# Gate weights of a routed expert stage: copied over the rows by DMA transfers in place of products with a selection matrix, and a third pair of PSUM banks for the expert inputs

## The chip, the cores and the metric

The kernel runs on all 8 cores of one Trainium2 chip, each with an eighth of the batch and no exchange between the cores. The metric is the device time of the slowest core, in microseconds.

## What is computed

A transformer block in float32 with 64 sequences of 128 tokens and width 128. Each sequence attends to its own context of 77 rows (16 heads of 8), and a feed-forward stage of 16 experts follows, of which each token uses 4, with a shared expert beside them. Cut to what matters:

```python
x = x + xattn(layernorm(x), ctx, ...)          # the front stage
xf = layernorm(x)
g = sigmoid(xf @ gate_w.T)                     # 16 values a token
topv, topi = top_k(g, 4)
combine = zeros_like(g).at[arange(T)[:, None], topi].add(topv / sum(topv))
hin = einsum('td,edh->eth', xf, e_win)         # 16 experts, hidden width 64
vin = einsum('td,edh->eth', xf, e_vin)
h = silu(hin) * vin * combine.T[:, :, None]    # the gate weight multiplies 64 rows alike
routed = einsum('eth,ehd->td', h, e_wout)
shared = silu(xf @ ws_in) * (xf @ vs_in) @ ws_out
x = x + shared + routed
```

## The kernel before

A core has 8 sequences. The front stage (layer norm, projections, scores, softmax, heads) runs one sequence after another. The feed-forward stage takes the sequences in two groups of 4, so 512 tokens a group. Hidden units lie on the 128 partitions and tokens on the free axis: nine tiles of 128 hidden units a group, eight of them with two experts of 64 each and one for the shared expert. A tile of a group is a piece; there are 18 pieces, 16 of them routed. In group 0 the shared tile is piece 0, in group 1 it is the last.

Each engine's instructions stand in a table (PE_ORDER, ACT_ORDER, DVE_ORDER, SP_ORDER, POOL_ORDER) of stage names with a number, and each engine works through its table in order, waiting on semaphores. A piece q goes through these stages:

- hidden (TensorE, L997 to L999): six products of 512 columns, three for the bank with hin and three for the bank with vin. Every float32 product is made of three with operands split in a high and a low part.
- tanh and gated for the first four pieces, silu for the rest (ScalarE L605 and L614, VectorE L786).
- times_value (VectorE L795 or L798): hid = ga * vin. Its end frees the vin bank.
- weights (TensorE, L1014): one product of the selection matrix pick (80 rows) with combT, the turned gate weights with a high part in rows 0 to 15 and a low part in rows 64 to 79. It writes each expert's gate weights to its 64 rows of a bank, comb_ps or exp_ps.
- weigh (VectorE, L803): hid times that bank.
- round_hidden (ScalarE L621), low (GpSimd L496, VectorE L808 for piece 17), and down (TensorE, L1030 to L1032), which adds three products to acc_ps.

The eight PSUM banks in this stage: hin_ps and vin_ps, front and back as the second pair (from piece 5 on, every other piece), comb_ps and exp_ps for the gate weights, acc_ps for the sum and score_ps for what is turned. Before the pieces of a group come the gate's stages (gate, gate_exp, gate_den to gate_comb on VectorE L742 to L773), then turn_comb (TensorE L972), comb_turned (ScalarE L601) and comb_low (VectorE L778). At the end group_sum, turn_sum, residual2 (VectorE L813) and three stores.

In the front stage SP spreads the query and key parts over rows with transfers kq<-qk_part (L403): 128 rows are read and 32 rows of 4 KB are written.

Of the kernel before, what the change touches and what calls it, by code (L numbers as in the profile page):

```python
# [65 lines left out]
LOW_AT, COMB = 64, 64 + EXPERTS  # L66
# [28 lines left out]
turn:5 score:10 turn_normal:0 score:11 shifted:5 project_out:0 project:5 turn_max:2 attend:1 project_v:5 score:12
score:13 turn_heads:1 shifted:6 shifted:7 turn_normal:1 score:14 score:15 shifted:8 project_out:1 turn:6 warm:0
turn_max:3 attend:2 project:6 score:16 turn_heads:2 shifted:9 shifted:10 score:17 turn_normal:2 shifted:11
project_v:6 score:18 project_out:2 score:19 attend:3 turn:7 turn_max:4 score:20 score:21 project:7 turn_heads:3
score:22 shifted:12 turn_normal:3 shifted:13 score:23 shifted:14 project_out:3 score:24 turn_max:5 attend:4 score:25
turn_ffn:0 turn_ffn:1 shifted:15 score:26 turn_ffn:2 turn_ffn:3 shifted:16 shifted:17 turn_heads:4 score:27 gate:0  # L100
turn_max:6 turn_normal:4 attend:5 score:28 shifted:18 project_out:4 turn_heads:5 score:29 shifted:19 turn_normal:5
project_v:7 score:30 project_out:5 shifted:20 score:31 hidden:0 turn_max:7 attend:6 hidden:1 shifted:21 turn_ffn:4
turn_heads:6 turn_comb:0 shifted:22 hidden:2 shifted:23 turn_normal:6 down:0 weights:1 attend:7 weights:2 hidden:3
turn_heads:7 turn_ffn:5 project_out:6 down:1 weights:3 turn_normal:7 hidden:4 project_out:7 down:2 hidden:5 hidden:6
weights:4 weights:5 turn_ffn:6 turn_ffn:7 hidden:7 gate:1 weights:6 hidden:8 hidden:9 weights:7 down:3 down:4
weights:8 hidden:10 hidden:11 hidden:12 turn_comb:1 down:5 down:6 hidden:13 weights:9 weights:10 down:7 down:8
weights:11 weights:12 hidden:14 hidden:15 weights:13 weights:14 down:9 down:10 down:11 down:12 weights:15 weights:16
hidden:16 hidden:17 turn_sum:0 down:13 down:14 down:15 down:16 down:17 turn_sum:1 turn_sum:2
"""
ACT_ORDER = """  # L110
first_turned_k:0 norm1:0 first_high_k:0 turned:0 norm1:1 high:0 turned:1 high:1 values:0 norm1:2 turned:2 norm1:3
high:2 values:1 norm1:4 values:2 norm1:5 turned:3 maxima:0 high:3 norm1:6 expo:0 values:3 expo:1 turned:4 expo:2
high:4 maxima:1 heads_out:0 values:4 norm1:7 expo:3 turned:5 heads_turned:0 expo:4 expo:5 high:5 maxima:2
heads_out:1 split_high:0 expo:6 values:5 heads_turned:1 expo:7 expo:8 turned:6 maxima:3 heads_out:2 high:6 norm2:0
expo:9 expo:10 heads_turned:2 expo:11 values:6 split_high:1 heads_out:3 turned:7 maxima:4 high:7 expo:12
heads_turned:3 expo:13 expo:14 norm2:1 maxima:5 norm2:2 heads_out:4 norm2:3 expo:15 ffn_in:0 expo:16 expo:17
gate_exp:0 maxima:6 heads_turned:4 heads_out:5 expo:18 heads_turned:5 expo:19 split_high:2 expo:20 tanh:0 maxima:7
norm2:4 round_hidden:0 tanh:1 heads_out:6 expo:21 values:7 comb_turned:0 expo:22 tanh:2 expo:23 round_hidden:1
heads_out:7 norm2:5 tanh:3 heads_turned:6 round_hidden:2 heads_turned:7 silu:4 silu:5 norm2:6 silu:6 norm2:7
ffn_in:1 silu:7 round_hidden:3 round_hidden:4 gate_exp:1 silu:8 silu:9 silu:10 round_hidden:5 round_hidden:6  # L120
round_hidden:7 round_hidden:8 comb_turned:1 silu:11 silu:12 silu:13 round_hidden:9 round_hidden:10 group_sum:0
silu:14 round_hidden:11 round_hidden:12 silu:15 round_hidden:13 round_hidden:14 round_hidden:15 silu:16 silu:17
round_hidden:16 round_hidden:17 group_sum:1 group_sum:2
"""
DVE_ORDER = """
preset:0 stats1:0 mean1:0 stats1:1 mean1:1 stats1:2 stats1:3 first_low_k:0 round_pick:0 low_qk:0 mean1:2 mean1:3
stats1:4 stats1:5 stats1:6 stats1:7 tail_values:0 low_qk:1 mean1:4 mean1:5 keys:0 mean1:6 tail_values:1 mean1:7
part_max:0 low_qk:2 part_max:1 part_max:2 tail_values:2 part_max:3 bias_rows:0 output_bias:0 low_qk:3 part_max:4
tail_values:3 part_max:5 part_max:6 part_max:7 low_qk:4 part_max:8 part_max:9 tail_values:4 one_over:0 normalise:0
part_max:10 part_max:11 residual1:0 low_qk:5 stats2:0 mean2:0 part_max:12 one_over:1 tail_values:5 normalise:1  # L130
part_max:13 part_max:14 part_max:15 residual1:1 split_low:0 stats2:1 one_over:2 low_qk:6 normalise:2 mean2:1
part_max:16 part_max:17 part_max:18 residual1:2 stats2:2 tail_values:6 part_max:19 part_max:20 part_max:21
one_over:3 normalise:3 part_max:22 low_qk:7 mean2:2 part_max:23 residual1:3 stats2:3 mean2:3 part_max:24 part_max:25
split_low:1 part_max:26 one_over:4 part_max:27 normalise:4 gate_den:0 gate_value:0 gate_top:0 part_max:28
residual1:4 one_over:5 normalise:5 part_max:29 gate_best:0 part_max:30 residual1:5 stats2:4 part_max:31 gate_rest:0
mean2:4 gate_keep:0 gated:0 times_value:0 tail_values:7 split_low:2 gate_comb:0 gated:1 times_value:1 one_over:6
comb_low:0 stats2:5 normalise:6 mean2:5 gated:2 times_value:2 weigh:1 weigh:2 gated:3 one_over:7 residual1:6
normalise:7 times_value:3 weigh:3 stats2:6 residual1:7 mean2:6 stats2:7 mean2:7 times_value:4 times_value:5
times_value:6 weigh:4 weigh:5 weigh:6 times_value:7 gate_den:1 gate_value:1 gate_top:1 times_value:8 times_value:9
gate_best:1 weigh:7 weigh:8 times_value:10 gate_rest:1 gate_keep:1 gate_comb:1 times_value:11 comb_low:1  # L140
times_value:12 weigh:9 weigh:10 times_value:13 weigh:11 weigh:12 weigh:13 times_value:14 times_value:15 weigh:14
weigh:15 times_value:16 weigh:16 times_value:17 residual2:0 low:17 residual2:1 residual2:2
# [15 lines left out]
def build(nc, x_d, ctx_d, ident_d, qkv_d, out_w_d, win_d, vin_d, wout_d, out_d):  # L158
    with ExitStack() as ctx:
# [31 lines left out]
        def unit_bank(j):  # L191
            return (score_ps, hin_ps, vin_ps)[j]
# [26 lines left out]
        def second(q):  # L219

            return q >= SECOND and q % 2 == 1

        def last_in_bank(q):

            return max((p for p in range(q) if second(p) == second(q)), default=None)
# [895 lines left out]
```

## Time and profile before

| | |
|---|---|
| time, median of 2 runs | 116.28 us (116.24 to 116.32) |
| profiled execution | 112.86 us |
| its span, slowest core | 111.1 us (cores 109.9 to 111.1) |
| TensorE busy | 103.2 us, 93% |
| ScalarE, VectorE, GpSimd busy | 76.1, 73.9, 65.4 us |
| DMA in all | 7.06 MB, mean 64 GB/s |

The busy times overlap, since the engines work beside each other. Which engine sets the pace of a stretch is seen in the busy time by stage, and what ended a wait in the chain and in the time-ordered rows. The slices of the page are 2.8 us long.

### The profile page before, as it was taken

The numbers are of one execution on the slowest core, as the hardware profiler recorded it, in microseconds if no ns is written. First come the engines' busy times: TensorE is split into PE (matmuls) and PEld (weight loads), VectorE is DVE, ScalarE is ACT, GpSimd is POOL, SyncE is SP. The second block draws the span as 40 slices with busy tenths as digits, with TensorE's granted clock in tenths as the row PEclk, the third lists the DMA queues.
The fourth block names the chain that finished last, engine by engine and source line by source line (L and its number), as shares of the span: only waits on it lengthen the run. The fifth ranks groups of instructions, "written<-read, shape, count | busy, mean of one in ns | idle before, by whom it ended". The sixth has DMA issues, their size and how long they took to land.

```text
span 111.1 us, 2406 instructions; the slowest of 8 cores (109.9 to 111.1 us)
## 1 busy us (share of the span) xinstructions
PE 103.2 (93%) x806; PEld 85.5 (77%) x806; DVE 73.9 (67%) x205; ACT 76.1 (69%) x183; POOL 65.4 (59%) x94
## 2 busy tenths in 40 slices
PE   3978999999999999999999999999999999999970
PEld 3848998889887988888877877877888868887740
DVE  5464459476578696876789995776479379275920
ACT  4133528979999899999498939468986557646420
POOL 7369239595849943869605434461922955988400
PEclk9999999999999999999999999999999999999997
DMA  2862194972626560481000000000000000000023
GB/s 82 239 181 74 47 159 112 173 147 62 188 58 169 132 139 13 117 191 52 0 0 0 6 3 0 0 0 3 0 6 0 0 0 0 0 0 0 27 68 94
DMA packets 12955, 7.06 MB, mean 64 GB/s; under 512 B 1168, under 2 KB 12944, under 8 KB 12944
## 3 DMA queue, kind: packets, MB, share of 16 engines
q1 hardware_dynamic: 12656, 6.57, 25.1%
q10 hardware_dynamic: 288, 0.36, 1.0%
q8 instruction: 6, 0.10, 0.4%
q14 instruction: 5, 0.04, 0.2%
HBM read 3.31 MB, written 0.52 MB: 35 GB/s over the span
## 4 chain that ended last, share of the span: by engine, by line
PE 69%; ACT 10%; DMA 7%; issue 4%; POOL 4%; SPq 2%; DVE 1%; DVEq 0%; POOLq 0%
PE acc_ps L834 6%; PE acc_ps L1030 4%; PE acc_ps L1032 4%; PE acc_ps L1031 4%; PE back L932 4%; DMA x_s<-in_x 4%; DMA kq<-qk_part 3%; PE score_ps L888 3%; ACT kq L568 3%; PE exp_ps L913 3%; PE comb_ps L1014 2%; POOL kz L374 2%; PE hin_ps L997 2%; PE hin_ps L999 2%; PE vin_ps L998 2%
## 5 line engine op out<-in xcount | busy, mean ns | idle before, releaser
L496 POOL TENSOR_TENSOR hid_lo<-hid,hid_hi 128x512 fp32r<-128x512 f32 x17 | 22.1, 1319 | 11.8 <-ACT hid_hi L621 11.7
L374 POOL TENSOR_TENSOR kz<-kq,ident_s 100x1024 fp32r<-100x1024 f32 (+1 forms) x14 | 18.3, 1326 | 4.8 <-DMA kq<-qk_part 4.7
L621 ACT CAST hid_hi<-hid 128x512 fp32r<-128x512 f32 x18 | 10.6, 623 | 6.1 <-DVE hid L803 6.1
L834 PE MATMUL acc_ps<-mx 128*128 128x128 f32 x58 | 12.9, 362 | 1.9 <-POOL mx L444 1.9
L693 DVE TENSOR_REDUCE mx<-score_ps 128x4 f32<-128x312 f32 x20 | 9.5, 477 | 5.0 <-PE score_ps L889 4.8
L834 PEld LDWEIGHTS acc_ps<-mx 128*128 128x128 f32 x58 | 11.2, 270 | 1.9 <-POOL mx L444 1.9
L579 ACT ACTIVATE pT<-exp_ps 128x512 f32<-128x512 f32 (+1 forms) x15 | 9.0, 598 | 1.0 <-PE exp_ps L913 0.8
L932 PE MATMUL back<-pT,vz 128*32 128x128 f32 x256 | 8.7, 275 | 0.0
L913 PE MATMUL exp_ps<-kq,kz 100*128 100x128 f32 (+1 forms) x60 | 8.5, 264 | 0.1
L803 DVE TENSOR_TENSOR hid<-hid,comb_ps 128x512 f32<-128x512 f32 x10 | 6.8, 684 | 2.3 <-PE comb_ps L1014 2.1
L487 POOL TENSOR_SCALAR ve<-mv 128x1 f32<-128x1 f32 x8 | 1.8, 229 | 10.9 <-DVE mv L732 10.6
L932 PEld LDWEIGHTS back<-pT,vz 128*32 128x32 f32 x256 | 6.5, 109 | 1.4 <-issue 1.1
L888 PE MATMUL score_ps<-kz,kq 96*128 96x256 f32 x20 | 7.4, 368 | 0.3 <-ACT kq L568 0.2
L1030 PE MATMUL acc_ps<-hid_hi,wout_hi 128*128 128x512 f32 x18 | 7.6, 422 | 0.0
L913 PEld LDWEIGHTS exp_ps<-kq,kz 100*128 100x128 f32 (+1 forms) x60 | 6.9, 171 | 0.7 <-ACT pT L579 0.4
L1031 PE MATMUL acc_ps<-hid_lo,wout_hi 128*128 128x512 f32 x18 | 7.1, 393 | 0.0
L1032 PE MATMUL acc_ps<-hid_hi,wout_lo 128*128 128x512 f32 x18 | 7.1, 392 | 0.0
L798 DVE TENSOR_TENSOR hid<-ga,vin_ps 128x512 f32<-128x512 f32 x7 | 4.8, 687 | 2.8 <-ACT ga L614 1.4
L568 ACT CAST kq<-hin_ps 4x128 fp32r<-4x128 f32 x24 | 6.2, 256 | 0.5
L798 DVE TENSOR_TENSOR hid<-ga,back 128x512 f32<-128x512 f32 x7 | 4.8, 683 | 2.5 <-ACT ga L614 2.2
L684 DVE SCALAR_TENSOR_TENSOR qk_part<-front,qkv_s,qk_part 128x128 fp32r<-128x128 f32 (+1 forms) x13 | 3.7, 326 | 3.6 <-ACT qk_part L532 3.6
L803 DVE TENSOR_TENSOR hid<-hid,exp_ps 128x512 f32<-128x512 f32 x6 | 4.1, 684 | 2.7 <-PE exp_ps L1014 2.7
(193 smaller groups left out, 301.7 us busy)
## 6 DMA issues: line engine op xcount, KB each, us to landing
kq<-qk_part SPq DMA_DIRECT2D x21, 128.0 KB, 3.4
x_s<-in_x SPq DMA_DIRECT2D x3, 128.0 KB, 3.9
ctx_s<-in_ctx SPq DMA_DIRECT2D x3, 128.0 KB, 3.9
win_f<-in_win SPq DMA_DIRECT2D x1, 320.0 KB, 6.3
vin_f<-in_vin SPq DMA_DIRECT2D x1, 320.0 KB, 4.0
wout_f<-in_wout SPq DMA_DIRECT2D x1, 320.0 KB, 4.0
win_f<-in_win SPq DMA_DIRECT2D x1, 256.0 KB, 3.7
vin_f<-in_vin SPq DMA_DIRECT2D x1, 256.0 KB, 5.3
```

Source lines behind the costliest of these rows:

```text
L374: last = eng.tensor_tensor(kz[:, n % 4, :, c0:c0 + QUART * w].rearrange("p u (l k) -> p u l k", l=QUART), kp[:, n % 4, :, k0:k0 + w].bitca ...
L496: pool.tensor_tensor(hid_lo[:, s, :], hid[:, s, :], hid_hi[:, s, :].bitcast(F32), ALU.subtract).then_inc(pool_lo_ok, 1)
L621: nc.scalar.copy(hid_hi[:, s, :], hid[:, s, :]).then_inc(hid_hi_ok, 1)
L798: dve.tensor_tensor(hid[:, q % HBUF, :], ga[:, q % GBUF, :], vin_bank(q)[:, :], ALU.mult).then_inc(hv_ok, 1)
L803: dve.tensor_tensor(hid[:, q % HBUF, :], hid[:, q % HBUF, :], comb_bank(q)[:, :], ALU.mult).then_inc(dve_hid_ok, 1)
L834: pe.matmul(acc_ps[:, c:c + TOK], ident if n else zeros, ident if n else zeros, start=True, stop=True)
L888: pe.matmul(by_head[:, :, 0:MAIN], qa[0:PARTS, s, u, :], kz[0:PARTS, s, u, 0:KM], start=True, stop=True)
L913: last = pe.matmul(exp_bank(n, c)[0:w, 128 * t:128 * t + 128], kz[:, s, u, c0:c0 + w], qa[:, s, u, :], start=True, stop=True)
L932: last = pe.matmul(pv_ps[VC * g:VC * g + VC, TOK * half:TOK * half + TOK], vz[:, s4, PAIRS * tail + t, :], pT[:, s, 8 + t // 2 if tail els ...
L1030: pe.matmul(acc_ps[:, :], wout_hi[:, w], hid_hi[:, s, :], start=(p == 0), stop=False, skip_group_check=True)
L1031: pe.matmul(acc_ps[:, :], wout_hi[:, w], hid_lo[:, s, :], start=False, stop=False, skip_group_check=True)
L1032: pe.matmul(acc_ps[:, :], wout_lo[:, w], hid_hi[:, s, :], start=False, stop=(p == HT - 1), skip_group_check=True).then_inc(wout_mm, 1)
```

## The change

The selection matrix pick, its rounding (round_pick), the low part of combT (comb_low) and the sixteen products of weights are gone. combT is kept as 16 rows in float32. In their place SP issues two transfers for each routed piece (send_w). Each reads one row of combT, an expert's weights for 512 tokens, with a step of zero over 64 repeats, and writes 64 rows of a buffer of spread_w in SBUF, of which there are WBUF = 4. weigh reads that buffer in place of a PSUM bank. The two banks set free, exp_ps and comb_ps, become a third pair for hin and vin, so that from piece 5 on three pairs take turns. The last two units of the output are turned in these banks too. xln2 shares its memory with xln. All five order tables are written anew, the front stage's part with small shifts only.

```diff
-LOW_AT, COMB = 64, 64 + EXPERTS
+WBUF = 4
@@
-        def second(q):
-
-            return q >= SECOND and q % 2 == 1
+        def pair(q):
+
+            return (q - SECOND + 1) % 3 if q >= SECOND else 0
@@
         def hin_bank(q):
-            return front if second(q) else hin_ps
+            return (hin_ps, front, exp_ps)[pair(q)]
 
         def vin_bank(q):
-            return back if second(q) else vin_ps
-
-        def comb_bank(q):
-            return exp_ps if second(q) else comb_ps
+            return (vin_ps, back, comb_ps)[pair(q)]
@@
-        pick = sb("pick", [COMB, SHARED * 128], F32R)
+        spread_w = sb("spread_w", [128, WBUF, FT])
@@
-        combT = sb("combT", [COMB, NB, TOK], F32R)
+        combT = sb("combT", [EXPERTS, NB, TOK])
@@
+            def send_w(q):
+
+                g, w, s = q // HT, routed(q), routed(q) % WBUF
+                sp.wait_ge(combT_ok, g + 1)
+                if w >= WBUF:
+                    sp.wait_ge(dve_hid_ok, w - WBUF + 1)
+                for l in range(128 // HID):
+                    e = 128 // HID * tile(q) + l
+                    sp.dma_start(spread_w[HID * l:HID * l + HID, s, :],
+                                 group_of(combT, g)[e:e + 1, :].unsqueeze(1).to_broadcast([1, HID, FT])).then_inc(w_in[s], 16)
@@
             def comb_turned(g):
                 act.wait_ge(combT_mm, g + 1)
-                nc.scalar.copy(group_of(combT, g), group_bank(g)[0:COMB, :]).then_inc(combT_hi, 1)
+                nc.scalar.copy(group_of(combT, g), group_bank(g)[0:EXPERTS, :]).then_inc(combT_ok, 1)
@@
             def weigh(q):
-                dve.wait_ge(comb_mm, routed(q) + 1)
+                dve.wait_ge(w_in[routed(q) % WBUF], 32 * (routed(q) // WBUF + 1))
                 dve.wait_ge(hv_ok, q + 1)
-                dve.tensor_tensor(hid[:, q % HBUF, :], hid[:, q % HBUF, :], comb_bank(q)[:, :], ALU.mult).then_inc(dve_hid_ok, 1)
+                dve.tensor_tensor(hid[:, q % HBUF, :], hid[:, q % HBUF, :], spread_w[:, routed(q) % WBUF, :], ALU.mult).then_inc(dve_hid_ok, 1)
@@
-            def weights(q):
...
-                pe.matmul(comb_bank(q)[:, :], pick[:, 128 * k:128 * k + 128], group_of(combT, g), start=True, stop=True
-                          ).then_inc(comb_mm, 1)
```

On SP the last rows of the queue, after the last transfers of the front stage, stand like this before:

```order
L427 DMA wout_f<-in_wout 128x4x128
L436 DMA out<-win_f 128x4x128
L436 DMA out<-win_f 128x2x128 x2
```

and like this now:

```order
L428 DMA wout_f<-in_wout 128x4x128
L438 DMA spread_w<-combT 64x1x512 x32
L448 DMA out<-win_f 128x4x128
L448 DMA out<-win_f 128x2x128 x2
```

The 32 new transfers stand between the last load and the stores.

On VectorE, where the gate of group 0 ends and the first routed piece is weighed, before (acc_ps<-gval is gate_keep, comb is gate_comb, combT is comb_low, hid<-hid,comb_ps is weigh):

```order
L768 TENSOR_TENSOR acc_ps<-gval,grest 128x64
L786 SCALAR_TENSOR_TENSOR ga<-th,hin_ps 128x512
L795 SCALAR_TENSOR_TENSOR hid<-ga,vin_ps 128x512
L705 TENSOR_TENSOR vz<-front,ident_s 56x8x16
L652 TENSOR_TENSOR wout_lo<-wout_f,wout_hi 128x1152
L773 TENSOR_TENSOR comb<-acc_ps,rsum 128x4x2x16
L786 SCALAR_TENSOR_TENSOR ga<-th,hin_ps 128x512
L795 SCALAR_TENSOR_TENSOR hid<-ga,vin_ps 128x512
L712 RECIPROCAL rden<-back 128x16
L778 TENSOR_TENSOR combT<-acc_ps,combT 16x512
```

and now:

```order
L773 TENSOR_TENSOR acc_ps<-gval,grest 128x64
L737 BN_AGGR mv2<-st2 128x2 x2
L778 TENSOR_TENSOR comb<-acc_ps,rsum 128x64
L698 TENSOR_REDUCE mx<-score_ps 128x4
L785 SCALAR_TENSOR_TENSOR ga<-th,hin_ps 128x512
L794 SCALAR_TENSOR_TENSOR hid<-ga,vin_ps 128x512
L663 TENSOR_TENSOR wout_lo<-wout_f,wout_hi 128x1152
L785 SCALAR_TENSOR_TENSOR ga<-th,hin_ps 128x512
L794 SCALAR_TENSOR_TENSOR hid<-ga,vin_ps 128x512
L710 TENSOR_TENSOR vz<-front,ident_s 56x8x16
L717 RECIPROCAL rden<-back 128x16
L723 TENSOR_TENSOR o_n<-back,rden 128x128
```

gate_comb has moved ahead of the first gated and times_value and of the split of wout, and comb_low is gone. Farther on, at the end of the stage, VectorE had weigh, times_value of piece 17, residual2 and low:

```order
L803 TENSOR_TENSOR hid<-hid,comb_ps 128x512
L798 TENSOR_TENSOR hid<-ga,back 128x512
L813 TENSOR_TENSOR win_f<-score_ps,x2 128x512
L808 TENSOR_TENSOR hid_lo<-hid,hid_hi 128x512
```

and has now:

```order
L802 TENSOR_TENSOR hid<-hid,spread_w 128x512 x2
L812 TENSOR_TENSOR win_f<-score_ps,x2 128x512
L797 TENSOR_TENSOR hid<-ga,back 128x512
L807 TENSOR_TENSOR hid_lo<-hid,hid_hi 128x512
```

The last two weigh stand together there, and times_value of piece 17 comes after residual2.

## Rows read from the trace of the kernel before

**Rows 1.** The page: busy time, and the span in 40 slices.
```profile
PE 103.2 (93%) x806; PEld 85.5 (77%) x806; DVE 73.9 (67%) x205; ACT 76.1 (69%) x183; POOL 65.4 (59%) x94
...
PE   3978999999999999999999999999999999999970
...
PEclk9999999999999999999999999999999999999997
DMA  2862194972626560481000000000000000000023
```

**Rows 2.** Busy time of each engine by stretch of the expert stage.
```profile
72.00:84.00 12.00, 12.00 (x58) 9.57 (x57) 8.14 (x22) 9.49 (x16) 5.89 (x9) 1.00 0.01 2
84.00:96.00 12.00, 12.00 (x54) 9.36 (x54) 8.19 (x22) 8.38 (x16) 8.22 (x7) 1.00 0.00 0
96.00:104.00 8.00, 8.00 (x38) 6.52 (x38) 5.44 (x9) 4.09 (x8) 5.92 (x6) 1.00 0.00 0
104.00:111.00 7.00, 3.56 (x16) 2.10 (x14) 2.36 (x4) 1.01 (x3) 1.14 (x1) 0.91 0.25 75
```
The columns are the stretch, its length, then the busy time (and count) of PE, PEld, DVE, ACT and POOL, the granted TensorE clock, the DMA share and GB/s.

**Rows 3.** The chain that ended last: shares, and steps in order.
```profile
PE 69%; ACT 10%; DMA 7%; issue 4%; POOL 4%; SPq 2%; DVE 1%; DVEq 0%; POOLq 0%
...
74.17 0.23 PE hin_ps L997
...
81.64 0.24 PE exp_ps L1014
```

**Rows 4.** Groups of instructions: the products of weights, weigh, and L808.
```profile
L803 DVE TENSOR_TENSOR hid<-hid,comb_ps 128x512 f32<-128x512 f32 x10 | 6.8, 684 | 2.3 <-PE comb_ps L1014 2.1
...
L1014 PE MATMUL comb_ps<-combT,pick 80*128 80x512 f32 x10 | 4.2, 416 | 0.0
...
L1014 PE MATMUL exp_ps<-combT,pick 80*128 80x512 f32 x6 | 2.4, 400 | 0.0
...
L808 DVE TENSOR_TENSOR hid_lo<-hid,hid_hi 128x512 fp32r<-128x512 f32 x1 | 1.3, 1298 | 0.1
```

**Rows 5.** SP's queue in order of time: three kq transfers issued in a row.
```profile
44.30 1.99 SPq L403 DMA_DIRECT2D kq<-qk_part  x3
```

**Rows 6.** DMA issues: count, KB each, median us to landing.
```profile
kq<-qk_part SPq DMA_DIRECT2D x21, 128.0 KB, 3.4
...
out<-win_f SPq DMA_DIRECT2D x2, 128.0 KB, 2.1
```

**Rows 7.** Short stretches with one transfer in each: a store, then two of kq.
```profile
109.20:109.60 0.40, 0.00 (x0) 0.00 (x0) 0.00 (x0) 0.00 (x0) 0.00 (x0) 1.00 1.01 303
45.60:46.00 0.40, 0.33 (x3) 0.14 (x2) 0.26 (x2) 0.40 (x2) 0.31 (x2) 1.00 0.98 278
46.35:46.55 0.20, 0.20 (x5) 0.08 (x9) 0.10 (x2) 0.18 (x1) 0.20 (x1) 1.00 0.98 328
```

**Rows 8.** All engines in order of time from 58 to 63 us.
```profile
58.12 0.21 DVE L768 TENSOR_TENSOR acc_ps<-gval,grest 128x64 f32<-128x64 f32 x1
...
58.56 1.06 ACT L568 CAST kq<-score_ps 4x128 fp32r<-4x128 f32 x4 [0.21 <-PE score_ps L897]
...
59.98 1.34 DVE L652 TENSOR_TENSOR wout_lo<-wout_f,wout_hi 128x1152 fp32r<-128x1152 f32 x1
...
60.73 1.73 POOL L496 TENSOR_TENSOR hid_lo<-hid,hid_hi 128x512 fp32r<-128x512 f32 x1 [1.12 <-ACT hid_hi L621]
...
61.25 0.28 DVE L773 TENSOR_TENSOR comb<-acc_ps,rsum 128x128 f32<-128x128 f32 x1
...
62.63 0.58 ACT L601 CAST combT<-acc_ps 80x512 fp32r<-80x512 f32 x1
```

**Rows 9.** All engines in order of time at the end, from the last weigh.
```profile
102.42 0.69 DVE L803 TENSOR_TENSOR hid<-hid,comb_ps 128x512 f32<-128x512 f32 x1
103.02 0.68 DVE L798 TENSOR_TENSOR hid<-ga,back 128x512 f32<-128x512 f32 x1
...
103.84 1.30 POOL L496 TENSOR_TENSOR hid_lo<-hid,hid_hi 128x512 fp32r<-128x512 f32 x1 [1.43 <-ACT hid_hi L621]
104.39 1.30 DVE L808 TENSOR_TENSOR hid_lo<-hid,hid_hi 128x512 fp32r<-128x512 f32 x1
```

More of the change, by code:

```diff
@@ L95 @@
[L95 to L108, printed above, removed]
+warm:0 warm:0 warm:0 project:1 project_v:0 warm:0 warm:0 warm:0 warm:0 warm:0 warm:0 project_v:1 turn:2 warm:0
@@ new lines @@
+turn_normal:5 score:30 project_out:5 shifted:20 score:31 hidden:0 turn_max:7 turn_comb:0 attend:6 shifted:21
+hidden:1 shifted:22 turn_ffn:4 turn_ffn:5 project_v:7 turn_heads:6 shifted:23 hidden:2 attend:7 turn_normal:6
+hidden:3 turn_heads:7 project_out:6 down:0 turn_normal:7 hidden:4 project_out:7 down:1 hidden:5 hidden:6 turn_ffn:6
+turn_ffn:7 hidden:7 gate:1 hidden:8 hidden:9 hidden:10 turn_comb:1 down:2 down:3 down:4 down:5 down:6 hidden:11
+hidden:12 down:7 down:8 hidden:13 hidden:14 hidden:15 hidden:16 down:9 down:10 down:11 down:12 hidden:17 turn_sum:0
@@ L109 @@
+down:13 down:14 down:15 down:16 down:17 turn_sum:1 turn_sum:2
 """
 ACT_ORDER = """
-first_turned_k:0 norm1:0 first_high_k:0 turned:0 norm1:1 high:0 turned:1 high:1 values:0 norm1:2 turned:2 norm1:3
-high:2 values:1 norm1:4 values:2 norm1:5 turned:3 maxima:0 high:3 norm1:6 expo:0 values:3 expo:1 turned:4 expo:2
+first_turned_k:0 norm1:0 first_high_k:0 turned:0 norm1:1 high:0 turned:1 norm1:2 norm1:3 high:1 values:0 values:1
+turned:2 high:2 norm1:4 norm1:5 values:2 turned:3 maxima:0 high:3 expo:0 expo:1 values:3 norm1:6 turned:4 expo:2
@@ L123 @@
-round_hidden:16 round_hidden:17 group_sum:1 group_sum:2
+heads_out:1 split_high:0 expo:6 values:5 heads_turned:1 expo:7 turned:6 expo:8 maxima:3 high:6 heads_out:2 expo:9
+expo:10 expo:11 values:6 heads_turned:2 split_high:1 heads_out:3 turned:7 maxima:4 high:7 norm2:0 heads_turned:3
+expo:12 expo:13 expo:14 maxima:5 norm2:1 norm2:2 heads_out:4 norm2:3 expo:15 ffn_in:0 expo:16 expo:17 gate_exp:0
+maxima:6 heads_out:5 heads_turned:4 expo:18 heads_turned:5 expo:19 split_high:2 expo:20 tanh:0 maxima:7
@@ L130 @@
[L130 to L139, printed above, removed]
@@ L140 @@
-gate_best:1 weigh:7 weigh:8 times_value:10 gate_rest:1 gate_keep:1 gate_comb:1 times_value:11 comb_low:1
-times_value:12 weigh:9 weigh:10 times_value:13 weigh:11 weigh:12 weigh:13 times_value:14 times_value:15 weigh:14
-weigh:15 times_value:16 weigh:16 times_value:17 residual2:0 low:17 residual2:1 residual2:2
+preset:0 stats1:0 mean1:0 stats1:1 mean1:1 first_low_k:0 stats1:2 mean1:2 stats1:3 mean1:3 stats1:4 low_qk:0
+tail_values:0 mean1:4 stats1:5 stats1:6 low_qk:1 stats1:7 keys:0 mean1:5 mean1:6 mean1:7 tail_values:1 part_max:0
@@ new lines @@
+stats2:2 part_max:22 part_max:23 mean2:2 residual1:3 low_qk:7 stats2:3 mean2:3 part_max:24 part_max:25 split_low:1
+part_max:26 one_over:4 part_max:27 normalise:4 gate_den:0 gate_value:0 gate_top:0 gate_best:0 part_max:28 one_over:5
+residual1:4 normalise:5 part_max:29 gate_rest:0 part_max:30 residual1:5 stats2:4 stats2:5 gate_keep:0 mean2:4
+mean2:5 gate_comb:0 part_max:31 gated:0 times_value:0 split_low:2 gated:1 times_value:1 tail_values:7 one_over:6
+normalise:6 weigh:1 gated:2 times_value:2 weigh:2 gated:3 one_over:7 residual1:6 normalise:7 times_value:3 stats2:6
@@ L143 @@
+mean2:6 weigh:3 residual1:7 stats2:7 mean2:7 times_value:4 weigh:4 times_value:5 weigh:5 times_value:6 times_value:7
+gate_den:1 gate_value:1 gate_top:1 gate_best:1 gate_rest:1 gate_keep:1 gate_comb:1 weigh:6 weigh:7 times_value:8
+weigh:8 times_value:9 times_value:10 weigh:9 weigh:10 times_value:11 weigh:11 times_value:12 weigh:12 times_value:13
+times_value:14 weigh:13 weigh:14 times_value:15 times_value:16 weigh:15 weigh:16 residual2:0 times_value:17 low:17
+residual2:1 residual2:2
 """
@@ L191, in unit_bank @@
         def unit_bank(j):
-            return (score_ps, hin_ps, vin_ps)[j]
+            return (score_ps, exp_ps, comb_ps)[j]
         def early(n):
@@ L813, in residual2 @@
                 dve.tensor_tensor(out_s[:, g, c], unit_bank(j)[:, c], group_of(x2, g)[:, c], ALU.add).then_inc(out_ok, 1)
-            run(DVE_ORDER, (preset, round_pick, keys, bias_rows, output_bias, first_low_k, split_low, stats1, mean1, low_qk, tail_values, part_max, one_over, normalise,
+            run(DVE_ORDER, (preset, keys, bias_rows, output_bias, first_low_k, split_low, stats1, mean1, low_qk, tail_values, part_max, one_over, normalise,
                             residual1, stats2, mean2, gate_den, gate_value, gate_top, gate_best, gate_rest, gate_keep, gate_comb,
-                            comb_low, gated, times_value, weigh, low, residual2))
+                            gated, times_value, weigh, low, residual2))
         @block.tensor
@@ L971, in turn_comb @@
                 for n in range(GROUP * g, GROUP * g + GROUP):
-                    last = pe.transpose(f_ps(n)[0:COMB, :], comb[:, n, :, :].rearrange("p r e -> p (r e)"), ident)
+                    last = pe.transpose(f_ps(n)[0:EXPERTS, :], comb[:, n, :], ident)
                 last.then_inc(combT_mm, 1)
@@ L996, in hidden @@
                         pe.wait_ge(on_ok, NB)
+                    else:
+                        pe.wait_ge(exp_ok, 3 * NB)
                     pe.matmul(ps[:, :], hi[:, w], group_of(f_hi, g), start=True, stop=False)
@@ L999, in hidden @@
                     pe.matmul(ps[:, :], lo[:, w], group_of(f_hi, g), start=False, stop=True).then_inc(done, 1)
-            def weights(q):
-                g, p = divmod(q, HT)
-                if p == (0 if g else 1):
-                    pe.wait_ge(combT_ok, g + 1)
-                    if g == 0:
-                        pe.wait_ge(pick_set, 1)
-                last = max((r for r in range(q) if second(r) == second(q) and routed(r) is not None), default=None)
-                if last is not None:
-                    pe.wait_ge(dve_hid_ok, routed(last) + 1)
-                else:
-                    pe.wait_ge(exp_ok, 3 * NB)
-                k = tile(q)
-                pe.matmul(comb_bank(q)[:, :], pick[:, 128 * k:128 * k + 128], group_of(combT, g), start=True, stop=True
-                          ).then_inc(comb_mm, 1)
             def down(q):
@@ L1048, in _ @@
             run(PE_ORDER, (warm, output_bias, first_turn_k, first_project_k, turn, project, project_v, score, turn_max, shifted, attend, turn_heads, turn_normal, project_out,
-                           turn_ffn, gate, turn_comb, hidden, weights, down, turn_sum))
+                           turn_ffn, gate, turn_comb, hidden, down, turn_sum))
 def constants():
@@ L1067, in constants @@
             sums[:, PAIRS + t, l] = (row // TAIL == 2 * (t % 2) + l) & own
[L1069 to L1070 removed]
+    return np.concatenate([ident, head, tail, sums.reshape(128, -1)], 1).astype(np.float32)
 def laid_out(i):
```

99 lines of the change are left out of this document (48 added, 51 removed).

## The prediction

> **What bounds the kernel now.** I read the page's busy shares and slices first [rows 1]. TensorE is busy 93% of the 111.1 us and every slice from the third to the last three stands at nine tenths, while VectorE, ScalarE and GpSimd stay under 70%. The DMA line is the second thing to see: it falls to zero from slice 20 on. So the expert stage, from about 60 us, has all DMA engines to itself. The table by stage says the same [rows 2]: from 72 to 96 us TensorE is busy 12.00 of every 12.00 us at full clock, the 1.00 of the rows or 2.4 GHz, VectorE 8.14 and 8.19, GpSimd 5.89 and 8.22, and the DMA share is 0.01 and 0.00. The chain that ended last goes 69% through TensorE [rows 3], and in the expert stage it steps through products of 0.23 to 0.24 us each [rows 3]. A product shown as 0.39 us in a group row overlaps its neighbour; its price in the sum is its step of the chain, 0.235 us.
>
> The profiled execution took 112.86 us: 111.1 us of span and 1.8 around it. The median of the two timed runs is 116.28, which is 3.4 more. I make the sum against the profiled execution and then say what I do with that difference.
>
> **What the change removes.** Sixteen products comb_ps or exp_ps<-combT,pick, ten and six of them [rows 4], leave TensorE: 16 x 0.235 = 3.8 us. On VectorE two subtractions for the low part of combT and the rounding of the selection matrix go; VectorE has about 3.8 us free in each 12 there [rows 2], so this is worth nothing by itself. The third pair of banks lets a piece's products start one more piece ahead of the VectorE reads. TensorE already waits for almost nothing in that stage [rows 2], so I price it at 0 to 2 us of gain, and 0 if something else sets the pace.
>
> **What it adds.** 32 transfers on SP, two for each of the 16 routed pieces. Each reads one row of combT (2 KB) 64 times and writes 64 rows of spread_w: 128 KB. They come in the order send_w:1 to send_w:16, each waiting for combT of its group and, from the fifth on, for the weigh four pieces back, which frees its buffer. weigh, which waited for a product, now waits for both transfers. Behind it on VectorE, whose queue is in order, stand the gates, times_value and the two last residual1; behind those ScalarE's rounding, GpSimd's low and TensorE's down. So whatever the transfers take, once it is more than the pieces' pace, is paid in full, 16 times.
>
> SP's issue: three issues of kq take 1.99 us, 0.66 us each [rows 5]. Two for a piece are 1.3 us. The pieces' pace now is 18 pieces in the 44 us from 60 to 104 us, 2.4 us each. The issue is hidden.
>
> The price of one transfer is the whole question, and no row shows one that reads a single row. **From below**: a store of 128 KB lands 2.1 us after its issue, one kq transfer of 128 KB in 3.4 [rows 6]. Those read 128 different rows, and the DMA engines share the work. Queued one behind the other they cost 0.66 us each, SP's issue, so 1.3 us a piece: fully hidden. **From above**: all 64 reads fetch the same 2 KB, from the same place in SBUF. If that place has one way out, about as wide as one DMA engine's, then sixteen engines asking for it get one engine's rate together. What is one engine's rate here? In 45.60 to 46.00 us only a kq transfer with 512-byte pieces runs (a piece is one contiguous stretch that an engine copies): share 0.98, 278 GB/s, so 278/16/0.98 = 17.7 GB/s an engine, 28.9 ns for 512 bytes. In 46.35 to 46.55 us one with 1024-byte pieces: 328/16/0.98 = 20.9 GB/s, 49.0 ns [rows 7]. The second 512 bytes cost 20.1 ns, which is 25.5 GB/s; the rest, 8.8 ns, is a fixed part of each piece that sixteen engines asking at once would hide from one another. At 25.5 GB/s a transfer of 131072 bytes takes 5.14 us; at the 512-byte rate with no hiding, 7.4 us.
>
> I take 5.14, the end from above. The reason is what the rows show of width: every engine and every kind of transfer runs at nearly the same 18 to 21 GB/s whatever is around it [rows 7], so the ways into SBUF look to be of this one width, and the high totals (303 to 328 GB/s) are only ever seen where a transfer touches 128 rows on its reading side. Here the reading side is one row. The two rows of a piece are neighbours (2k and 2k+1), so I take them to share one way too.
>
> The Trainium skill, page "SBUF — State Buffer", section "Door 1: The DMA port swizzle", states that DMA bandwidth follows the number of SBUF ports that the partitions reach, that partitions 0 to 3 share one port, and that one port gives about 27 GB/s. By it a transfer would take an estimated 4.8 us, and the forecast below would be 11 us lower; it speaks against this change as my reading of the rows does, and no row here shows a one-port transfer.
>
> **The sum.** combT of group 0. Before, gate_comb ran at 61.25 us on VectorE and ScalarE copied the turned result at 62.63 [rows 8]. In the new order gate_comb stands ahead of the gate and the split of wout, right behind gate_keep (58.12 us, 0.21), so comb is ready at 58.6, and the copy stands behind maxima:7, which ends at 59.6 [rows 8]. combT is there at 60.2. The first transfer moves its first bytes about 1.7 us later (2.1 us of the store less the 0.43 that 128 KB take at 303 GB/s; I count it once, for start and receipt together) [rows 6, 7]. Then 32 x 5.14 = 164.5 us without a gap: three pieces are always queued, and combT of group 1 needs only the weigh of the fifth routed piece, at about 113 us, while the queue lasts to 144. The last one lands at 60.2 + 1.7 + 164.5 = 226.4. Behind it the tail: from the start of the last weigh (102.42) to the end of the span (111.1) are 8.7 us now [rows 9]; the new order puts residual2:0 and times_value:17 behind it and times_value:17 no longer overlaps the other units, 0.7 more; and TensorE, idle most of the time since 62 us, will have a lower clock: it goes from 1.00 to 0.91 already in the last stage, where it is busy for half the time [rows 2], so 0 to 2.5 us on 2.5 us of products, 1.5 taken. Span 226.4 + 8.7 + 0.7 + 1.5 = 237.3, with 1.8 around it 239.1. The 3.4 us between profiled and timed runs I do not add: where the transfers set the pace, what slows the engines has room. I round to **238 us**. What of this lies beside other work: all of the 3.8 us saved, and everything TensorE does after 62 us, about 42 us.
>
> Own range of this case: 222 to 262. The lower end has a rate of 28 GB/s (150 us for all), the upper 22.5 (186 us). The flat 7.4 us would even give about 311.
>
> **Rivals.**
> 1. *The transfers are hidden.* Many engines read the same row at once with no narrow way, or the reads are served together. For it: the full totals of 303 and 328 GB/s [rows 7], and 3.4 us to landing against four buffers of 2.4 us a piece. Then TensorE stays the bound: 112.86 - 3.8 - (0 to 2) = 107 to 109 profiled, and with the 3.4 us that the timed runs are above it 110.4 to 112.5; 111.5 taken. This is the case on the other side, faster. It decides at a price of 1.2 us for each transfer: under that, two fit in a piece.
> 2. *Hidden, but VectorE pays.* weigh now reads both inputs from SBUF, and GpSimd's low reads SBUF too, 1.3 us each. The one such VectorE instruction before, L808, took 1298 ns for 512 columns although L652 does 1152 columns in 1341 [rows 4, 8], and it ended 0.55 us after GpSimd's low (103.84 + 1.30) [rows 9]; the PSUM form takes 684. The other way round, GpSimd's low that began under L652 took 1.73 us [rows 8]. If every weigh pays this, 16 x 0.61 = 9.8 us more VectorE. It is busy 31.3 of 44 us between 60 and 104 [rows 2]; less 1.4 for the two subtractions, plus 9.8, is 39.7 in the 40.2 us that TensorE would need: both full, and the gain goes into waits. 113 to 119 us. The Trainium skill, "SBUF — State Buffer", section "Who interferes with whom", states that a VectorE instruction with two SBUF inputs contends with a GpSimd instruction that reads SBUF; the L808 row agrees. In my forecast this is hidden under the waits.
> 3. *Two ways.* The two rows of a piece, or the transfers of different pieces, are served beside each other: 82 us instead of 164.5, so 156; 130 to 190. Against it: the rows are neighbours.
> 4. *Only the starts are late*, some us at each group while the rest is hidden: 119 to 126.
>
> **Chances.** Forecast case 0.66, of which 0.58 within 222 to 262; rival 1 0.14; rival 2 0.08, nearly all within 2% of 116.28; rival 3 0.08; rival 4 0.04. Two per cent is about what a measurement of this kernel tells from no change. Slower 0.78, same 0.08, faster 0.14. The range from 112 to 262 leaves out 0.08 of the first case and some 0.09 of rival 1.
>
> **What the changed profile would show.** DMA slices of nonzero share from 61 us to the end, at about 25 GB/s in all and a high share (engines held by slow pieces); the busy time of TensorE under 50%, its clock low; VectorE's longest wait before weigh, released by spread_w<-combT, some 10 us each; weigh starts 10.3 us apart. If transfers land in 3 to 4 us although queued, and TensorE is still at nine tenths, rival 1 or 2 holds, and the mean of weigh (684 or 1300 ns) tells which. If weigh starts stand 5 us apart, it is rival 3. A combT much later than 60 us would make the start wrong, and a gap in the DMA line near 140 us the count of 32 without a gap.

## The result, and the profile after

The changed kernel takes 207.52 us, median of 11 runs (205.81 to 211.28); the kernel before 114.96, median of the 10 runs beside them. The ratio is 1.835, 95% interval 1.825 to 1.845. (Runs in which the cores of one die ran slower than the other's are left out of all ratios; without them the kernel before takes about 113 us, so most of the 3.4 us that I saw between its profiled and its timed runs were such a disturbance.) The profiled execution took 208.13 us, 206.3 of span and 1.8 around it.

The page of the changed kernel, its parts 1 and 2 and the head of its part 4, which answer to [rows 1] and [rows 3]:

```profile
PE 125.7 (61%) x794; PEld 97.4 (47%) x794; DVE 71.7 (35%) x201; ACT 76.7 (37%) x183; POOL 65.6 (32%) x94
...
PE   4998998999999426447483953391251485330343
...
PEclk9999999999699967676967595557555769555558
DMA  5636547144006898998899798889898798889611
GB/s 134 154 101 144 125 105 208 47 122 113 3 0 20 27 31 27 40 27 29 45 29 29 46 27 26 47 27 27 43 28 27 46 27 27 43 27 27 24 51 51
...
SPq 55%; PE 15%; DMA 14%; issue 6%; DVE 4%; ACT 3%; POOL 2%; POOLq 1%; DVEq 0%; ACTq 0%
```

A slice is 5.2 us here. Up to the twelfth nothing is new. From the thirteenth on the DMA line stands mostly at eight and nine tenths, where it was zero before, and the line under it says what for: 27 GB/s, less than a tenth of the 303 and 328 of [rows 7]. Sixteen engines are busy and hardly anything moves. The second thing to see is the pattern 27, 27, 45: two slices of the low rate and one of 43 to 47, again and again. TensorE's share and clock have fallen with it, and the chain, 69% TensorE before, is 55% SP's queue (the issuing of transfers).

What weigh reads and waits for, by tile, and the table of DMA issues, which answers to [rows 6]:

```profile
L438 SPq DMA_DIRECT2D spread_w<-combT x32: 553/4506/4800, 62.6 to 181.2; - x32
L802 DVE TENSOR_TENSOR hid<-hid,spread_w x16: 691/692/693, 74.5 to 196.3; 128x512 f32<-128x512 f32 x16
...
  DMA spread_w<-combT: 103.7, 16
...
DMA to landing us min/median/max: 7.0/15.1/17.6
```

```profile
spread_w<-combT SPq DMA_DIRECT2D x32, 128.0 KB, 15.1
kq<-qk_part SPq DMA_DIRECT2D x21, 128.0 KB, 3.1
```

All sixteen weigh waited, 103.7 us in all, for transfers that land 15.1 us after their issue where kq's, of the same size, land in 3.1. The chain puts this down to SP, but SP is not the cause. Its issue of a transfer, 609 ns in the median for kq before, lasts 4506 here, and its waits for semaphores hold one for combT (14.0 us) and none for a weigh. I read this as a queue behind it that is full; the trace has no row of the queue's length.

Busy time by stretch shows the two rates (the columns are those of [rows 2]):

```profile
84.00:92.00 8.00, 4.74 (x12) 3.35 (x12) 2.22 (x8) 2.76 (x4) 2.34 (x4) 0.59 0.90 28
96.00:100.00 4.00, 4.00 (x17) 3.06 (x15) 0.00 (x0) 1.64 (x4) 1.30 (x1) 0.83 0.68 45
144.00:148.00 4.00, 1.48 (x3) 0.66 (x3) 0.00 (x0) 0.27 (x1) 0.64 (x1) 0.50 0.81 47
150.00:157.00 7.00, 2.35 (x6) 1.32 (x4) 0.00 (x0) 0.00 (x0) 0.77 (x1) 0.50 0.91 28
```

28 GB/s for all sixteen DMA engines together is 4.7 us for a transfer of 128 KB. The starts of weigh show where the faster stretches lie, on VectorE in order of time:

```profile
110.47 0.69 DVE L802 TENSOR_TENSOR hid<-hid,spread_w 128x512 f32<-128x512 f32 x1 [8.61 <-DMA spread_w<-combT]
...
115.97 0.69 DVE L802 TENSOR_TENSOR hid<-hid,spread_w 128x512 f32<-128x512 f32 x1 [0.82 <-DMA spread_w<-combT]
...
125.92 0.69 DVE L802 TENSOR_TENSOR hid<-hid,spread_w 128x512 f32<-128x512 f32 x1 [9.25 <-DMA spread_w<-combT]
...
132.07 0.69 DVE L802 TENSOR_TENSOR hid<-hid,spread_w 128x512 f32<-128x512 f32 x1 [4.87 <-DMA spread_w<-combT]
```

These are the pieces of tiles 4, 5, 6 and 7 of group 0. From tile 4 on, an odd tile follows the even one before it in 5.5 to 6.4 us, and the next even one comes 9.5 to 10.0 after that. Two tiles are four rows of combT: rows 8 to 11, then 12 to 15. The mean is (196.29 - 74.49)/15 = 8.12 us a piece, 4.06 a transfer.

### The profile page after: what moved, and what is told of

Read it like the earlier page. It is cut to its first block, busy times and chain, and to the rows that moved or that the text cites. A ratio compares the mean times of both kernels' runs of the same rounds, so it can differ in the third digit from the quotient of the medians.

```text
span 206.3 us, 2420 instructions; the slowest of 8 cores (201.3 to 206.3 us)
## 1 busy us (share of the span) xinstructions
PE 125.7 (61%) x794; PEld 97.4 (47%) x794; DVE 71.7 (35%) x201; ACT 76.7 (37%) x183; POOL 65.6 (32%) x94
## 4 chain that ended last, share of the span: by engine, by line
SPq 55%; PE 15%; DMA 14%; issue 6%; DVE 4%; ACT 3%; POOL 2%; POOLq 1%; DVEq 0%; ACTq 0%
SPq L438 53%; DMA spread_w<-combT 7%; DMA win_f<-in_win 3%; PE acc_ps L833 2%; DMA ctx_s<-in_ctx 2%; DMA kq<-qk_part 2%; PE exp_ps L912 1%; PE back L931 1%; PE score_ps L887 1%; SPq L404 1%; DVE win_lo L663 1%; POOL kz L375 1%; POOLq L160 1%; POOL hid_lo L508 1%; PE front L861 1%
## 5 line engine op out<-in xcount | busy, mean ns | idle before, releaser
L802 DVE TENSOR_TENSOR hid<-hid,spread_w 128x512 f32<-128x512 f32 x16 | 11.1, 692 | 103.7 <-DMA spread_w<-combT 103.7
L1015 PE MATMUL acc_ps<-hid_hi,wout_hi 128*128 128x512 f32 x18 | 11.0, 612 | 21.3 <-POOL hid_lo L508 21.3
L1015 PEld LDWEIGHTS acc_ps<-hid_hi,wout_hi 128*128 128x128 f32 x18 | 5.1, 282 | 24.6 <-POOL hid_lo L508 23.7
L998 PE MATMUL comb_ps<-f_hi,vin_hi 128*128 128x512 f32 x4 | 2.8, 692 | 14.3 <-DVE hid L797 14.3
L1016 PE MATMUL acc_ps<-hid_lo,wout_hi 128*128 128x512 f32 x18 | 9.7, 541 | 0.0
L998 PE MATMUL hin_ps<-f_hi,win_hi 128*128 128x512 f32 x9 | 5.3, 589 | 6.7 <-DVE ga L785 6.7
L1017 PE MATMUL acc_ps<-hid_hi,wout_lo 128*128 128x512 f32 x18 | 9.4, 521 | 0.0
L998 PE MATMUL back<-f_hi,vin_hi 128*128 128x512 f32 x5 | 3.2, 647 | 9.6 <-DVE hid L797 9.6
L998 PEld LDWEIGHTS comb_ps<-f_hi,vin_hi 128*128 128x128 f32 x4 | 1.0, 261 | 16.5 <-DVE hid L797 16.5
L998 PE MATMUL front<-f_hi,win_hi 128*128 128x512 f32 x5 | 2.8, 567 | 8.5 <-ACT ga L626 4.4
## 6 DMA issues: line engine op xcount, KB each, us to landing
spread_w<-combT SPq DMA_DIRECT2D x32, 128.0 KB, 15.1
```

Of the source, the lines that this page charges most:

```text
L802: dve.tensor_tensor(hid[:, q % HBUF, :], hid[:, q % HBUF, :], spread_w[:, routed(q) % WBUF, :], ALU.mult).then_inc(dve_hid_ok, 1)
L998: pe.matmul(ps[:, :], hi[:, w], group_of(f_hi, g), start=True, stop=False)
L1015: pe.matmul(acc_ps[:, :], wout_hi[:, w], hid_hi[:, s, :], start=(p == 0), stop=False, skip_group_check=True)
L1016: pe.matmul(acc_ps[:, :], wout_hi[:, w], hid_lo[:, s, :], start=False, stop=False, skip_group_check=True)
```

## The experiments

**The same transfers from 64 different rows.** One edit:

```diff
-                                 group_of(combT, g)[e:e + 1, :].unsqueeze(1).to_broadcast([1, HID, FT])).then_inc(w_in[s], 16)
+                                 group_of(f_f, g)[HID * l:HID * l + HID, :]).then_inc(w_in[s], 16)
```

> The 32 transfers keep their number, size, destination, queue and waits, but each reads 64 different rows of an SBUF tensor (rows of f_f) in place of one row 64 times; so the experts are weighted with other numbers than the gate weights. Theory 1 (all reads of one row go through one narrow way of about 27 to 30 GB/s): landing falls from a median of 15.1 us to under 4, weigh waits for nothing long, the time falls from 207.5 to 108 to 119 us, and this is what the change would be worth if the transfers were hidden. Rival (the writing side, 64 rows of 2 KB, or the 2 KB pieces themselves are slow): stays at 200 or more.

113.13 us in a single run. The kernel before took 116.77 beside it, in a run where one core had 115.0 us of span and the others 109.7 to 111.2, so these 3.6 us show no gain; the ratio for distinct rows stands under the third pair below. The tile's rows:

```profile
L438 SPq DMA_DIRECT2D spread_w<-f_f x32: 461/580/1893, 63.2 to 95.8; - x32
L802 DVE TENSOR_TENSOR hid<-hid,spread_w x16: 677/701/1783, 67.8 to 102.1; 128x512 f32<-128x512 f32 x16
...
DMA to landing us min/median/max: 2.2/2.3/3.8
```

Same number, bytes, destination and waits: 15.1 us to landing became 2.3, and SP's issue is back at 580 ns. Neither the writing side nor the size of the pieces (2 KB, what a DMA engine copies in one stretch) was slow. All of the loss is in where the reads come from.

**The same row read 64 times, from HBM.** The source is a 2 KB row of an input:

```diff
-                                 group_of(combT, g)[e:e + 1, :].unsqueeze(1).to_broadcast([1, HID, FT])).then_inc(w_in[s], 16)
+                                 x_d[GROUP * g:GROUP * g + 1].rearrange("b t d -> b (t d)")[:, FT * e:FT * e + FT].unsqueeze(1).to_broadcast([1, HID, FT])).then_inc(w_in[s], 16)
```

> As the changed kernel, but each transfer reads one 2 KB row of an input in HBM 64 times in place of one SBUF row; so the experts are weighted with other numbers than the gate weights. Theory 1 (the narrow way is that of the SBUF row): mostly gone, 108 to 130 us. Rival (reading the same 2 KB again and again is slow wherever it lies, since the requests for one address go one after another): 150 us or more.

112.38 us, and 2.9 us to landing in the median. So reading one address again and again is not slow by itself; it is slow when it is a row of SBUF.

**The rows of a piece in other places.** Two kernels with the true gate weights. comb gets 128 columns, so that after the turn expert 2k stands on row 4k and expert 2k+1 on row 4k+32 or 4k+64:

```diff
-                dve.tensor_tensor(comb[:, of(g), :], small_ps(g, 3), rsum[:, of(g)].unsqueeze(2).to_broadcast([TOK, GROUP, EXPERTS]),
+                dve.tensor_tensor(comb[:, of(g), :].rearrange("p b (h f) -> p b h f", h=4)[:, :, 0:1+1:1, 0::4], small_ps(g, 3).rearrange("p b (k l) -> p b l k", l=2),
+                                  rsum[:, of(g)].unsqueeze(2).unsqueeze(3).to_broadcast([TOK, GROUP, 2, 8]),
...
-                    e = 128 // HID * tile(q) + l
+                    e = 4 * tile(q) + 32 * l
```

> combT is laid out over the partitions: the two rows of a piece stand 32 partitions apart and pieces 4 apart. Theory 1 with ways shared as in groups of four rows and their neighbours 32 further: a piece's two transfers share a way and the next piece has another. In the changed kernel two pieces on one way take 16.1 us, 3.2 less than 4 x 4.8, which I read as the overlap at the change to another way; so a piece takes 9.6 - 3.2 = 6.4 us in place of 8.1, and the time is 207.5 - 16 x 1.7 = 180 us. Rival (the way belongs to four neighbouring rows alone): every transfer has another way than the one before, the same time as with rows 64 apart, about 155.

> As the kernel with the rows 32 apart, with 64 in place of 32. Theory 1: every transfer reads through another way than the one before, two or three are served beside each other: about 2.4 us a transfer in place of 4.05, 207.5 - 32 x 1.6 = 155 us, 130 to 170. Rival (the way is not tied to the place of the row; each queue serves one transfer after another at 27 to 30 GB/s whatever the row): stays at 200 to 208.

182.9 us with 32, 148.54 with 64. The long stretch of the expert stage in the changed kernel, with the rows 32 apart, and with the rows 64 apart:

```profile
80.00:190.00 110.00, 52.88 (x150) 36.65 (x148) 22.03 (x56) 21.67 (x37) 20.00 (x20) 0.67 0.88 33
```
```profile
80.00:160.00 80.00, 45.72 (x144) 32.53 (x144) 20.88 (x54) 21.18 (x37) 18.75 (x19) 0.77 0.84 41
```
```profile
80.00:130.00 50.00, 36.03 (x132) 26.66 (x132) 19.12 (x47) 19.26 (x34) 17.78 (x16) 0.83 0.88 62
```

The DMA engines are about equally busy (0.84 to 0.88) and move 33, 41 and 62 GB/s. By the starts of weigh a piece takes 8.12, 6.56 and 4.33 us. Between the last two only the places of the rows differ. Call what the reads of some rows share, and what limits them together, a way. Two rows 32 apart still share a way, two rows 64 apart do not; if each four rows had had a way of their own, both kernels would have been alike. Both came near what was written for them, 180 and 155.

**Eight copies of each row.** The full computation. One more VectorE instruction a group repeats the gate weights, the turn puts each expert's on eight rows 4 apart, and a transfer reads those 8 rows 8 times each:

```diff
+                dve.wait_ge(comb1_ok, g + 1)
+                dve.tensor_copy(comb8[:, of(g), :].rearrange("p b (h j r) -> p (b h) j r", h=4, j=8),
+                                comb[:, of(g), :].rearrange("p b (h r) -> p (b h) r", h=4).unsqueeze(2).to_broadcast([TOK, 4 * GROUP, 8, 4])).then_inc(comb_ok, 1)
...
-                                 group_of(combT, g)[e:e + 1, :].unsqueeze(1).to_broadcast([1, HID, FT])).then_inc(w_in[s], 16)
+                                 group_of(combT, g)[32 * (e // 4) + e % 4:32 * (e // 4) + e % 4 + 29:4, :].unsqueeze(1).to_broadcast([8, HID // 8, FT])).then_inc(w_in[s], 16)
```

> The full computation with the true gate weights. gate_comb's result is copied eight times by one more VectorE instruction of 512 columns, so that the turn on TensorE puts each expert's weights on eight rows 4 apart; each transfer reads those 8 rows 8 times each in place of one row 64 times. Theory 1: eight ways of 27 to 30 GB/s serve 128 KB in 0.6 us, two for a piece in 1.2 or, with half of the DMA engines, 1.4, under the pieces' 2.4: all hidden, landing under 4 us, the time within 1% of the kernel that reads distinct rows (some 112 to 114), against 207.5. It should be even with the kernel before or up to 3% faster. Rival (reading any row more than once is what is slow): 8 reads in place of 64 leave a cost, 120 us or more.

114.39 us, 10 runs; ratio to the kernel before 1.0049 (0.9998 to 1.0100). The loss of 94 us is gone and weigh waits 1.1 us in all for its transfers. It is no gain: even with the kernel before, and 2.4% behind the kernel that reads distinct rows (0.9813, the kernel with three pairs below, in which down:2 is also moved).

**The third pair of banks.** With distinct rows, once with three pairs and once with two:

```diff
-            return (q - SECOND + 1) % 3 if q >= SECOND else 0
+            return (q - SECOND + 1) % 2 if q >= SECOND else 0
```

> The kernel that reads distinct rows, with down:2 moved in TensorE's table ahead of hidden:10, as the next kernel needs it. Weighted with other numbers than the gate weights. It is here to be compared with two pairs of banks: expected within 0.5% of the kernel that reads distinct rows, about 113.

> As the kernel beside it with three pairs (distinct rows, down:2 ahead of hidden:10), with two pairs of banks, as in the kernel before. Weighted with other numbers than the gate weights. The third pair was priced at 0 to 2 us. If it gives slack that VectorE's longer instructions need: 1 to 4 us slower than three pairs. Rival (TensorE never waited for a bank): no difference.

Three pairs: ratio to the kernel before 0.9813 (0.9739 to 0.9886), from the runs of 110.73 and 111.02 us. Two pairs: ratio 1.0200 (1.0084 to 1.0316), from 114.52 and 116.00. So the third pair is worth about 3.9%, some 4.4 us, in these order tables; they were written for three pairs and not written anew for two, and how much of the 4.4 us a better order would give back was not tried. Between 84 and 96 us, first with three pairs, then with two:

```profile
84.00:96.00 12.00, 11.43 (x49) 8.97 (x48) 10.28 (x13) 7.06 (x14) 10.77 (x7) 1.00 0.76 175
```
```profile
84.00:96.00 12.00, 10.26 (x45) 7.97 (x46) 8.32 (x12) 6.89 (x13) 8.10 (x6) 1.00 0.57 130
```

TensorE is busy 11.43 us with three and 10.26 with two. Just before, VectorE goes through the gate of group 1, from 78.80 to 81.68 us with three pairs and from 80.56 to 83.43 with two. With two, the products of hidden:10 then wait for a bank that the times_value behind the gate frees:

```profile
85.29 0.50 PE L998 MATMUL vin_ps<-f_hi,vin_hi 128*128 128x512 f32 x1 [1.30 <-DVE hid L797]
```

turn_comb:1 stands behind them in TensorE's table and ran at 86.09 us, with three pairs at 82.20. A further pair lets the products run ahead over the gate.

**GpSimd's low without reads.** The kernel of distinct rows, with low writing zeros:

```diff
-                pool.tensor_tensor(hid_lo[:, s, :], hid[:, s, :], hid_hi[:, s, :].bitcast(F32), ALU.subtract).then_inc(pool_lo_ok, 1)
+                pool.memset(hid_lo[:, s, :].bitcast(F32), 0.0).then_inc(pool_lo_ok, 1)
```

> As the kernel that reads distinct rows, but GpSimd's low writes zeros and reads nothing, so the low part of the hidden values is left out (but for piece 17) and the weights are other numbers. With transfers hidden weigh took 1014 ns in the mean against 692 where it waited for its transfer. Theory (two SBUF inputs of VectorE and GpSimd's reads hinder each other): weigh is back at 680 to 700 ns and the time falls by 0 to 3 us. Rival (the DMA writes into SBUF, or the two SBUF inputs by themselves, lengthen weigh): stays near 1000.

The groups of weigh and low, with distinct rows first, then with the memset:

```profile
L508 POOL TENSOR_TENSOR hid_lo<-hid,hid_hi 128x512 fp32r<-128x512 f32 x17 | 24.4, 1453 | 11.1 <-ACT hid_hi L633 11.1
L802 DVE TENSOR_TENSOR hid<-hid,spread_w 128x512 f32<-128x512 f32 x16 | 15.9, 1014 | 1.0 <-DVE hid L794 0.5
```
```profile
L802 DVE TENSOR_TENSOR hid<-hid,spread_w 128x512 f32<-128x512 f32 x16 | 10.8, 689 | 1.5 <-DMA spread_w<-f_f 0.6 <-DVE hid L794 0.5
L508 POOL MEMSET hid_lo<- 128x512 f32 x17 | 8.9, 526 | 22.5 <-ACT hid_hi L633 22.5
```

weigh is back at 689 ns, with the same transfers under way. So the 325 ns more in the mean are the meeting with GpSimd's reads; two SBUF inputs alone, or the DMA's writes, don't cost it. The time is 111.98 us, ratio 0.9842 (0.9757 to 0.9926), the same within the intervals as the 0.9813 of the kernel above, which has the reads and down:2 moved: 5 us of VectorE time that were worth nothing measurable there.

**Eight copies in another order.** A version for use, with down:2 moved ahead of hidden:10, so that TensorE does not wait at turn_comb:1:

```diff
-turn_ffn:7 hidden:7 gate:1 hidden:8 hidden:9 hidden:10 turn_comb:1 down:2 down:3 down:4
+turn_ffn:7 hidden:7 gate:1 hidden:8 hidden:9 down:2 hidden:10 turn_comb:1 down:3 down:4
```

> The full computation: eight copies of each gate row, with down:2 moved in TensorE's table ahead of hidden:10 and so ahead of turn_comb:1. With eight copies TensorE waited 0.55 us at turn_comb:1 for the one more VectorE instruction of the gate's chain; the product that is ready fills that wait. Expected 0.3 to 0.8 us faster than eight copies, so between 1% faster and even with the kernel before. Rival (the gap to the kernel that reads distinct rows, 2.4%, is in the transfers, which use half of the DMA engines): no change, 0.5% slower than before.

112.79 us, 13 runs; ratio to the kernel before 0.9963 (0.9919 to 1.0008). That is 0.9% better than eight copies without the move, as far as two ratios taken apart tell (their intervals just overlap), and even with the kernel before. The product of turn_comb:1 waits for nothing in its trace; it waited 0.55 us without the move. No version with the true gate weights beat the kernel before clearly. What keeps 1.5% between this and distinct rows is open: the added instruction (0.43 us a group) and the longer gate chain with it, or the transfers, whose DMA share stands at 5 tenths in most slices where distinct rows reach 8, as if half of the DMA engines took part. It was not taken apart.

## Why the prediction was right, and where it missed

The mechanism was right: one row of SBUF gives one narrow rate to all who read it, no cover is long enough, and the time comes to nearly twice that of before. The direction was given 0.78. That this rate is about one DMA engine's was a guess from kq rows that read 128 rows; no run ties the two together, and 27 to 28 GB/s against 25.5 is luck as much as reasoning. The time was not right: 238 forecast, 207.5 measured, outside the case's own range of 222 to 262, inside the wide one. By its steps, in the profiled executions:

- *The start.* combT was forecast ready at 60.2 us; the copy ran at 62.02 and SP issued at 62.62. gate_comb came 1.0 late (59.61), the turn stood behind hidden:0 and turn_max:7 and ran at 60.74, the copy waited for maxima:7. 2.4 us later than forecast.
- *One transfer alone.* 5.14 us forecast. Both transfers of the first piece had landed 11.9 us after the first issue; less the 1.7 of start and receipt that is 5.1 each. In the long stretches of the low rate 28 GB/s make 4.7, so the term held within a tenth, and was too high where it counts 32 times.
- *32 in a row.* Here the sum failed by most. I multiplied the lone price by 32, in the belief that neighbouring rows share one way and so all sixteen do. They share it by fours. Where the queue passes from one four to the next, there are stretches of 45 and 47 GB/s. I read them as some engines still on the old way and others already on the new one, both at their rate; the kernels with the rows moved bear this out, though no row shows which engine read what. The mis-sized term is 32 x 5.14 = 164.5, with the 1.7 before it 166.2; measured from the first issue to the start of the last weigh 133.7, which is 32.5 less. Of these, 32 x (5.14 - 4.7) = 14 are the rate and the other 18 the overlap. Other places of the rows bring a piece from 8.12 us to 6.56 and 4.33 for the same bytes.
- *The tail.* 10.9 us forecast with the order's 0.7 and the clock's 1.5; 10.0 measured. The clock was 0.64 there in the mean and 0.50 from 199 to 202 us, the lower of the two levels, 1.2 GHz, where down's products step by 0.43 us in place of 0.235. TensorE had been busy 14.30 of 36 us before.
- Together: 2.4 - 32.5 - 0.9 = -31.0, which is 206.3 against 237.3.
- *The hidden terms.* SP's issue of 0.66 us each was called hidden; here it lasts 4.5 us behind the slow transfers, which cost nothing more as far as the trace shows. The third pair was priced at 0 to 2 us, since TensorE waited for almost nothing before; with the transfers hidden it is worth about 4.4. I had read how rarely TensorE waits in the old kernel, but the slack that is needed over VectorE's gate is a matter of the new one.
- *The signs.* The DMA share, the waits of weigh and TensorE's low clock came as foretold. TensorE's busy time under 50% did not (61% of the span), nor weigh starts 10.3 us apart (8.12 in the mean).

The tail of the changed kernel, all engines in order of time, against [rows 9]:

```profile
196.29 0.69 DVE L802 TENSOR_TENSOR hid<-hid,spread_w 128x512 f32<-128x512 f32 x1 [5.64 <-DMA spread_w<-combT]
...
200.06 0.63 PE L1017 MATMUL acc_ps<-hid_hi,wout_lo 128*128 128x512 f32 x1
200.48 0.63 PE L1015 MATMUL acc_ps<-hid_hi,wout_hi 128*128 128x512 f32 x1
```

The rivals. Rival 1, hidden transfers, fell with the 15.1 us to landing. Its price of 111.5 lies near the 110.73 and 111.02 of distinct rows, but by luck: it holds 3.4 us of disturbance and a gain of 3.8 to 5.8, and the gain with hidden transfers was 1.9%, some 2.1 us. So even with hidden transfers the 3.8 us of products taken from TensorE did not come back in full; where the rest went was not taken apart. Rival 2 is true as a mechanism and did not decide: hidden, weigh takes 1014 ns in the mean, about halfway between the 684 and the 1300 that I gave it, and 692 in the changed kernel, where GpSimd mostly waits. Rival 3, two ways beside each other, was forecast at 156 and is near what rows 64 apart made, 148.5; in the changed kernel itself a part of it happens, at each fourth row. I gave it 0.08 as an all-or-nothing case; the truth lay between it and the forecast.

The Trainium skill, page "SBUF — State Buffer", section "Door 1: The DMA port swizzle", has partitions 0 to 3 and 32 to 35 on one port, 64 to 67 on another, and about 27 GB/s for one port. The low rate of 27 to 28 GB/s, the step at each fourth row, the sharing of rows 32 apart and the parting of rows 64 apart all agree with it. The prediction named its rate and its first four rows and used neither in the sum: by the table sixteen rows lie on four ports, four transfers of a group on each, and the question what happens at the change of port was there to be asked.

## What to carry to other kernels

A transfer that reads one SBUF row many times is priced by the reading side: 128 KB took 7.0 us to landing at the least from one row, 4.7 to 5.1 of them for the bytes, and 2.3 us to landing from 64 rows. Ask of each transfer how many different groups of four rows it reads, and count two groups 32 apart as one, before bytes or count; the writing side was the same in all these runs. If a row must be spread, first make copies of it on rows of different ways, as the eight copies do; and before a PSUM operand is moved to SBUF, look whether GpSimd reads SBUF at the same time.

## What the hardware showed that I had not expected

- A queue of transfers over changing ways runs faster than its transfers one by one: 4.06 us each in the mean against 4.7 to 5.1 alone, 2.17 (half of 4.33) where each has another way than the one before it.
- The same repeated read costs little from HBM: 2.9 us to landing against 15.1 in the queue from SBUF, and 2.3 from 64 different rows of SBUF.
- Behind slow transfers the issuing engine is held too: an issue took 4506 ns in the median against 609. Whoever reads the chain alone would blame SP.
